# One semaphore per gathered row instead of one per group of six or seven rows, in a segment-max over gathered edges

### What is the reference?

```python
h = batch_norm(x @ w1.T + b1, g1, bt1)              # (6250, 256)
src, dst = edge_index[0], edge_index[1]             # 200,000 edges, dst sorted
diff = h[src] - h[dst]
m = jax.ops.segment_max(diff, dst, num_segments=N)  # per node, over its edges
m = jnp.where(jnp.isfinite(m), m, 0.0)
hg = jnp.concatenate([h, m], axis=-1)
hg = jax.nn.gelu(batch_norm(hg @ wg.T + bg, gg, btg))
out = batch_norm(hg @ w2.T + b2, g2, bt2) + res
...
h = jnp.einsum('bfd,edh->bfeh', x, W1) + b1         # eight experts, three layers each,
...                                                 # weighted by a softmax and summed
```

### What does the change do?

Each of the 46 slots gets a semaphore of its own, `s_row[k]`. GpSimd's gather of step k adds 16 to it in place of the group's `s_g[g]`, and every step of the chain whose row was gathered waits for its own row; before, the first step of a group waited for all rows of the group. GpSimd's own waits, the stores, the other engines' waits and the order of every engine's work stay. Since this takes 39 semaphores more, those of finished stages are cleared and used again in two places instead of one.

```diff
-        s_g = [sem(f"s_g{k}") for k in range(NG)]
+        s_row = [sem(f"s_row{k}") for k in range(STEPS)]
...
-        def gathered(i, g):
-
-            return 16 * sum(by_pool(j, g) for j in range(i + 1))
+        def picked_row(i, k):
+
+            return k >= PSLOT and 1 <= i <= PK
+
+        def gathered(i, k):
+
+            return 16 * sum(not picked_row(j, k) for j in range(i + 1))
...
                             pool.indirect_dma_start(ring[:, k, :], None, runs[0:N, :],
                                                     bass.IndirectOffsetOnAxis(ap=src_i[:, STEPS * i + k:STEPS * i + k + 1], axis=0)
-                                                    ).then_inc(s_g[g], 16)
+                                                    ).then_inc(s_row[k], 16)
...
                 def chain(i, k):
-                    if k in GO:
-                        dve.wait_ge(s_g[GO.index(k)], gathered(i, GO.index(k)))
+                    if not picked_row(i, k):
+                        dve.wait_ge(s_row[k], gathered(i, k))
                     if k == PSLOT and 1 <= i <= PK:
                         dve.wait_ge(s_pe, i)
...
+        SCAN_ONLY = s_st + [s_ids, s_ch, s_from, s_sel, s_win, s_half, s_count, s_accS, s_back, s_ohd, s_oha, s_ohf, s_ab, s_pe, s_acc0, s_idp,
+                            s_tt, s_tst, s_tev, s_zh, s_zl, s_part, s_xh, s_xl, s_xs, s_A, s_aev]
...
                 sp.wait_ge(s_w2, 16)
+                for s in HEAD_ONLY:
+                    sp.sem_clear(s)
...
+        spare.extend(HEAD_ONLY)
...
-                for s in HEAD_ONLY:
+                for s in SCAN_ONLY:
                     sp.sem_clear(s)
...
-        spare.extend(HEAD_ONLY)
+        spare.extend(SCAN_ONLY)
```

More of the change, by code:

```diff
@@ L599, in build @@
         s_tt, s_tst, s_tev, s_zh, s_zl, s_srcf, s_srcT, s_srcS, s_srcD = sem("s_tt"), sem("s_tst"), sem("s_tev"), sem("s_zh"), sem("s_zl"), sem("s_srcf"), sem("s_srcT"), sem("s_srcS"), sem("s_srcD")
-        s_row, s_c4, s_c5, s_c6, s_c7, s_p2d = (sem(f"s_c{k}_") for k in range(6))
+        s_rowe, s_c4, s_c5, s_c6, s_c7, s_p2d = (sem(f"s_c{k}_") for k in range(6))
         s_wa, s_wd, s_bgx, s_bgxp, s_wah, s_wal, s_A, s_aev = (sem("s2_" + k) for k in "wa wd bgx bgxp wah wal A aev".split())
@@ L793, in _ @@
                 with nc.allow_non_contiguous_dma(reason="127 single elements, once"):
-                    sp.dma_start(rowi[0:1, 0:P - 1], bass.AP(io["dst"].tensor, WIN - 1, [[0, 1], [WIN, P - 1]])).then_inc(s_row, 16)
-                    sp.dma_start(rowi[0:1, P:2 * P - 1], bass.AP(io["dst"].tensor, WIN, [[0, 1], [WIN, P - 1]])).then_inc(s_row, 16)
+                    sp.dma_start(rowi[0:1, 0:P - 1], bass.AP(io["dst"].tensor, WIN - 1, [[0, 1], [WIN, P - 1]])).then_inc(s_rowe, 16)
+                    sp.dma_start(rowi[0:1, P:2 * P - 1], bass.AP(io["dst"].tensor, WIN, [[0, 1], [WIN, P - 1]])).then_inc(s_rowe, 16)
                 rounds(body)
@@ L900, in first_ends @@
                 def first_ends():
-                    dve.wait_ge(s_row, 32)
+                    dve.wait_ge(s_rowe, 32)
                     dve.tensor_copy(rowf[0:1, 0:P - 1], rowi[0:1, 0:P - 1])
@@ L1323, in build @@
         y = plan.at("y", [P, 3, TPC, C], F32, free0 + MAT + 3 * 2 * EW * 4)
-        s_res = [ctx.enter_context(nc.semaphore(f"s5_res{k}")) for k in range(3)]
-        s_fw = [ctx.enter_context(nc.semaphore(f"s6_fw{k}")) for k in range(3)]
+        s_res = [sem(f"s5_res{k}") for k in range(3)]
+        s_fw = [sem(f"s6_fw{k}") for k in range(3)]
         def residual(sp, c):
```

### What does the profiler show before the change?

How to read it: one execution, slowest core, us unless ns; L and a number is a source line. 1 busy time by engine, 2 the same in 40 slices (tenths; PEclk the granted TensorE clock), 3 DMA queues, 4 the chain that set the end, 5 groups by cost and what they waited for, 6 DMA issues and landing times. The chain is left out here.

```text
span 3094.2 us, 38106 instructions
## 1 busy us (share of the span) xinstructions
PE 2776.4 (90%) x13907; PEld 2339.3 (76%) x13907; DVE 1995.7 (65%) x3943; ACT 1907.0 (62%) x2623; POOL 1526.1 (49%) x1538
## 2 busy tenths in 40 slices
PE   6698999999999999999999719298799999999998
PEld 5577777777777777777777619187699999999998
DVE  6676777777777677677767643398555565565644
ACT  6476777676777777777676506116456565565554
POOL 1577777777777777777777777641000000000000
PEclk9899999999999999999999959599899999999999
DMA  7567676677767666666666666521324334243231
GB/s 225 167 235 239 232 253 233 236 237 234 239 236 243 220 214 221 211 226 215 218 220 214 218 226 202 174 68 74 81 95 136 124 115 138 103 138 114 101 108 62
DMA packets 165040, 560.27 MB, mean 181 GB/s; under 512 B 31318, under 2 KB 68502, under 8 KB 157684
## 3 DMA queue, kind: packets, MB, share of 16 engines
q1 hardware_dynamic: 87204, 354.70, 31.4%
q0 software_dynamic: 77648, 203.13, 22.9%
HBM read 320.71 MB, written 237.00 MB: 180 GB/s over the span
## 5 line engine op out<-in xcount | busy, mean ns | idle before, releaser
L644 POOL DMA_INDIRECT ring<-runs,src_i x1444 | 1441.2, 998 | 517.0 <-issue 376.4
L1037 PE MATMUL ps<-oh,zhl 128*128 128x512 f32 x2940 | 1207.1, 411 | 93.9 <-DVE oh L820 85.0
L1039 PE MATMUL ps<-oh,zhl 128*128 128x512 f32 x2940 | 1166.6, 397 | 0.0
L814 DVE SCALAR_TENSOR_TENSOR ring<-ring,pen 128x256 f32<-128x256 f32 x1564 | 754.5, 482 | 550.8 <-DMA ring<-runs,src_i 524.5
L666 ACT ACTIVATE oh<-ids,nodeneg 128x512 fp32r<-128x512 f32 x840 | 604.3, 722 | 449.4 <-PE ps L1039 447.2
L1037 PEld LDWEIGHTS ps<-oh,zhl 128*128 128x128 f32 x2940 | 565.3, 192 | 248.2 <-DVE oh L820 109.0
L1039 PEld LDWEIGHTS ps<-oh,zhl 128*128 128x128 f32 x2940 | 565.0, 192 | 128.3
L671 ACT ACTIVATE oh<-oh,ones 128x512 fp32r<-128x512 f32 x840 | 574.6, 708 | 0.0
L820 DVE TENSOR_SCALAR oh<-ps,nodef 128x512 fp32r<-128x512 f32 x630 | 469.9, 746 | 36.2 <-PE ps L1039 35.4
L1603 ACT ACTIVATE av<-ps,vecs 128x896 f32<-128x896 f32 x224 | 246.3, 1099 | 331.7 <-PE ps L193 331.7
L1751 DVE TENSOR_TENSOR h2l<-av,h2h 128x896 fp32r<-128x896 f32 x112 | 122.3, 1093 | 203.5 <-ACT h2h L1605 203.5
(11 more groups left out here) (294 smaller groups left out, 3593.0 us busy)
## 6 DMA issues: line engine op xcount, KB each, us to landing
runs<-ring SPq DMA_DIRECT2D x136, 896.0 KB, 4.2
fw<-wsp SPq DMA_DIRECT2D x56, 1536.0 KB, 6.5
runs<-ring SPq DMA_DIRECT2D x102, 768.0 KB, 4.0
ring<-runs,src_i POOLq DMA_INDIRECT x1444, 3.1
ids<-srcT_d SPq DMA_DIRECT2D x30, 256.0 KB, 5.4
res_d<-x_all SPq DMA_DIRECT2D x7, 896.0 KB
y<-res_d SPq DMA_DIRECT2D x7, 896.0 KB, 7.4
part<-in_Wx SPq DMA_DIRECT2D x16, 384.0 KB, 6.9
```

The costliest lines, as they stand in the source:

```text
L644: pool.indirect_dma_start(ring[:, k, :], None, runs[0:N, :], bass.IndirectOffsetOnAxis(ap=src_i[:, STEPS * i + k:STEPS * i + k + 1], axis= ...
L814: dve.scalar_tensor_tensor(out=ring[:, k, :], in0=ring[:, before, :], scalar=pen[:, STEPS * i + k:STEPS * i + k + 1], in1=ring[:, k, :], o ...
L1037: pe.matmul(ps[:, two + k, :], z_hi(g)[:, v, cols], oh[:, v, :], start=g == 0 and v == 0, stop=False, skip_group_check=True)
L1039: r = pe.matmul(ps[:, two + k, :], z_lo(g)[:, v, cols], oh[:, v, :], start=False, stop=False, skip_group_check=True)
```

### How long did it take before?

| | |
|---|---|
| median of three runs | 3091.79 us (3091.23 to 3093.86) |
| the profiled execution, its own time | 3095.99 us |
| span of its profile | 3094.2 us |
| busy: PE / DVE / ACT / POOL | 2776.4 / 1995.7 / 1907.0 / 1526.1 us |
| the chain's steps on `ring` | 1,564, from 124.2 to 1985.3 us |
| indirect gathers into `ring` | 1,444, from 98.5 to 1978.5 us |
| mean granted clock of TensorE | 0.951 of full speed |

### What was predicted before the run?

The prediction took GpSimd's gathers to bound the kernel where the change acts. From 3091.8 us it took 2.6 us for the end of the scan and zero for collisions, giving 3089 us, range 3071 to 3099.

### Faster or slower?

Change in run time: -0.42%.

| | before | after |
|---|---|---|
| median | 3092.83 us (3089.27 to 3097.53, 8 runs) | 3079.27 us (3076.94 to 3083.52, 8 runs) |
| ratio | | 0.9958, 95% interval 0.9947 to 0.9969 |
| gathers into `ring`: busy, mean | 1441.2 us, 998 ns | 1430.2 us, 990 ns |
| gathers: first to last start | 98.5 to 1978.5: 1880.0 us | 100.4 to 1969.6: 1869.2 us |
| last gather's start to the next block's first work on VectorE | 11.03 us | 9.95 us |

The change made the kernel faster: by 0.42% in the ratio, by 13.6 us in the medians. The profiled spans differ by 12.0 us (3094.2 and 3082.2). Of these 10.8 us are the stretch from the first to the last gather, 1.1 us the end of the scan and 2.0 us the part behind it; before its first gather the changed kernel was 1.9 us later.

The account below looks back on a forecast made before the run.

Parts of the forecast that it names:

- GpSimd sets the pace: In the scan: 1,444 gathers, 998 ns each and about 0.30 us apart, never wait for the chain; VectorE's 524.5 us are slack.
- The collisions, put at zero: Gathers' duration beside chain steps: spread-out steps meet gathers about as often as bursts; change zero, some 15 us either side.
- Within 0.2%: Whole kernel's time: the outcome of a change within 0.2%, chance 0.47, against 0.33 for faster and 0.20 for slower.
- The strongest rival: In the scan: each landing-released step meets every gather, doubling the 65 us to about 3154 us; no chance of its own.
- The end of the scan, 2.6 us: After the last gather: five of the last six steps are done earlier, one of about 0.5 us remains; removes 2.6 us.

### Why was the prediction wrong in its main term, and right in its frame?

**The cause.** The changed kernel is 13.6 us faster by the medians (ratio 0.9958, interval 0.9947 to 0.9969), mainly because fewer of GpSimd's gathers are held up by a step of VectorE's chain. The 1,444 gathers' busy time fell from 1441.2 to 1430.2 us, and the stretch from the first to the last from 1880.0 to 1869.2 us. A step reads two tiles in SBUF; if one starts 0.35 to 0.1 us before a gather, the gather takes up to 0.25 us longer, the more the later the step began. With the first input of 1,200 of the 1,564 steps moved to PSUM, which leaves out their running maximum and keeps the step's duration, the gathers took 1399.2 us and the kernel 3051.7. On top of that edit the waits per row brought 1.8 us instead of 13.6. Another 1.1 us came from the end of the scan. The rest isn't placed: the parts behind the scan, with the same work, differ by up to 5.6 us between the profiles.

**GpSimd sets the pace: right.** The prediction held that GpSimd's gathers, 998 ns each and 0.30 us apart, bound the scan, that it never waits for the chain, and that VectorE's 524.5 us of waiting for rows were slack. The gaps between gathers stayed at 439.8 and 439.9 us in all, none over 0.32 us, the waits fell only to 502.3 us in sum, and what was won between the first and the last gather, 10.8 us, came from the gathers' own duration.

**The collisions, put at zero: wrong, and the main miss.** It had seen that the mean gather lay above the median, 65 us in all, and that part of this came from steps beside it. It gave no figure for that part, which the kernel with 1,200 steps reading PSUM puts at 42 us or more. It then reasoned that steps spread out would meet the gathers about as often as in bursts. They meet them less often: gathers over 1.0 us (after the first 200 us) fell from 297 to 219 of some 1,370. The term is −11 us, within the 15 us allowed to either side, and only that allowance keeps the measured 3079 in the range of 3071 to 3099, 10 us under the 3089 that the sum gave. The bounds themselves don't come from the sum, as 3089 with 15 us to either side is 3074 to 3104. "Within 0.2%" got the largest chance and the kernel came out 0.42% faster. The strongest rival, that every step released by a landing meets a gather and the time rises to 3154 us, didn't come: the share of steps that start 0.35 to 0.05 us before a gather fell from 22% to 17% over the scan, and from 33% to 13% behind 1760 us, where VectorE does little but steps.

**The end of the scan, 2.6 us: right in kind, too large.** The last six steps were indeed done earlier: the last one ended 3.25 us after the last gather's start instead of 7.25 us. But the next block began only 1.08 us sooner. The waits of SyncE's queue at the scan's end show why, before and after (waited for, us, times, longest):

```profile
SPq L802 <- DMA runs<-ring: 2.8, 1, 2.8
SPq L633 <- PEq L633: 0.2, 1, 0.2
```
```profile
SPq L637 <- PEq L637: 3.1, 1, 3.1
SPq L806 <- DMA runs<-ring: 2.8, 1, 2.8
```

The last store took as long, 2.8 us, and then SyncE waited 3.1 us instead of 0.2 for the block to end. In the changed kernel, GpSimd (the last gather) and VectorE did this:

```profile
1969.62 0.95 POOL L648 DMA_INDIRECT ring<-runs,src_i  x1 [0.31 <-issue]
```
```profile
1970.25 1.70 DVE L818 SCALAR_TENSOR_TENSOR ring<-ring,pen 128x256 f32<-128x256 f32 x3 [1.84 <-DMA ring<-runs,src_i]
1972.39 0.48 DVE L818 SCALAR_TENSOR_TENSOR ring<-ring,pen 128x256 f32<-128x256 f32 x1 [0.44 <-DMA ring<-runs,src_i]
1979.58 0.29 DVE L1127 COPY rowx<-ps 128x128 f32<-128x128 f32 x1 [6.70 <-PEq L637]
```

From the last gather's start to the next block's first work it is 9.95 to 10.13 us in all six kernels whose last waits were finer than a group, though their last step ended anywhere from 3.25 us (a wait per row) to 4.87 us (per half group) after that start; with a wait per group it is 11.03 and 11.08. So something else ends the block there. TensorE and ScalarE had done nothing since over 33 us before that start. In the changed kernel's trace SyncE is through with its block 6.8 us after the last gather's start, GpSimd's first semaphore instruction at the block's end comes at 9.7 us, and the other engines' follow within 0.13 us; in the kernel before GpSimd's comes at 10.80 us, 0.04 us behind SyncE. So GpSimd's own end of the block is the one waited for after the change; what GpSimd does until then the trace doesn't show. With waits per row in the last group alone the kernel took 3088.7 us against 3092.9, so the end isn't where most of the 13.6 us were made.

**What stays open.** Why the steps keep clearer of the gathers' starts with a wait per row isn't settled. It isn't that a step released by a landing keeps clear and the others don't: in the changed kernel 18% of the released steps and 17% of the others start 0.35 to 0.05 us before a gather, and both were 22% before. With a wait for two rows the kernel took 3086.9 us and for half a group 3090.5, so most of the gain needs the wait per row. Moving the first three steps of each group 0.75 us later behind the wait left the time at 3078.0 us, though the timeline shows gathers over 1.0 us rise from 219 to 257. The moment decides for each single collision, but no run controlled the moments well enough to say how the pattern arises.

### What carries over to other kernels?

Where GpSimd issues indirect gathers without a pause, the mean of its instruction less its median, times the count, bounds what could be won by keeping the other engines out of its way; here that was 65 us. Look at what VectorE is running 0.12 us after each gather's start, above all instructions with both inputs in SBUF. A change of VectorE's waits that looks like slack can then move the time by moving those instructions. Taking one of the two inputs from PSUM was worth three times as much here (41 us against 13.6), in a kernel that leaves out the running maximum; it is open to algorithms that can have that input in PSUM. A shortened tail should be checked against the other engines' ends of the same block, since the next one takes over.

### What did the runs show of the hardware that was not expected?

- A gather isn't slowed in proportion by a step beside it. Where it is held, it is longer by the time from 0.12 us after its own start to the running step's end (the median of 262 gathers before and of 185 after). A step that starts during the gather costs the gather next to nothing, and itself takes at most 0.49 us (1,097 steps before, 1,208 after), so the gather doesn't hold the step off for its 0.95 us. The Trainium skill, SBUF — State Buffer, § SBUF: two separate sides, says that whichever starts first holds the pair for its whole instruction. For a step that began 0.1 us or more before the gather this agrees with the rows. It doesn't for the gather, as the 0.49 us show, nor for a step that began less than 0.05 us before it: 81 such gathers before and 59 after took 953 ns in the median.
- The one-hot tiles that VectorE makes from PSUM, 0.75 us each, hold nothing up. In the kernel before, 277 gathers after 200 us had such an instruction running from 75 ns before their start to 0.13 us behind it, and 280 in the changed kernel: they took 953 ns in the mean, and at most 17 ns more.
- The end of the scan came no sooner than 9.95 us after the last gather's start in any run, though in the changed kernel the last step began 2.77 us after it.
